# A fused two-layer transformer: embedding by tokens, with weight preparation moved into the experts stage

## The chip, the cores and the metric

The kernel runs on one core of a Trainium2 chip. The metric is the time of one execution in device microseconds (us), as the median of several runs. The engines are TensorE (PE; PEld is its weight load), VectorE (DVE), ScalarE (ACT), GpSimd (POOL) and SyncE (SP), which here only issues DMA transfers. Sixteen DMA engines carry what SyncE and GpSimd issue.

## The reference

32 samples of 114 tokens with 256 features: 37 come from an image (36 patches and a class token), 77 are words.

```python
proj = einsum('bnk,dk->bnd', patches, W) + b            # 36 patches of 768 numbers
h = concatenate([cls, proj], axis=1) + pos_embedding      # 37 rows
h = concatenate([h, take(embeddings, x_txt, axis=0)], axis=1)   # + 77 words = 114 rows
h = h + attn0(layernorm(h))       # 16 heads of 16, causal
h = h + experts(layernorm(h))     # 64 experts of width 32, top 4 by hashed similarity
h = h + attn1(layernorm(h))       # 16 heads of 64, causal
h = h + quant_ffn(layernorm(h))   # gate/up/down, inner width 704, 8-bit fake quantisation
# weights: scale = max(abs(w), axis=1) / 127;  w_q = round(w / scale) * scale
```

## The kernel before

H holds the residual stream for the whole run, [token, sample, feature], with the token as the partition. The stages follow each other as blocks; all engines meet at a block's end: `embed`, `attention` (a0), `scale_weights`, `experts` (f0), `attention` (a1), `quant_ffn` (f1). Every stage from the attention on goes over 16 pairs of samples, one pair a slot: `run_slots` writes out the first and last slot, and loops over the middle ones. Within a slot the order of each engine's work is written by hand; `Banks` assigns shared PSUM banks, from lists of (step, use) for the first, middle and last slots.

`embed` does four things at once.

- Patches: 11 tiles of three samples, 3 x 37 = 111 rows (a row of zeros stands for the class token). PE multiplies (L1804), DVE adds positions into `rows` (L1900), and SyncE copies each sample's 37 rows from `rows` into H (L1772): 32 transfers, each to partitions 0 to 36.
- Words: GpSimd issues one indirect gather of 77 rows per sample (L1781), 32 in all, after `build_consts` has made the constants (L283 to L300). The last constants are `iota` and `sel`, which the experts need.
- Weights of the early stages: chunks of up to 768 columns through a ring of three buffers, split by ACT (L1839) and DVE (L1895) into a high and a low bf16 half. The attention's biases are split in three on three partitions.
- Weights of the quantised network: DVE finds the range per row (L1880), scales and rounds each of 14 tiles (L1847, L1852), PE transposes them (L1795, 36 transposes), ACT copies them to `guT` and `dT` (L1824 to L1830). They are used in the last stage.

At the end SyncE waits for its copies and GpSimd for its gathers.

In the attention a0, GpSimd's slot has four products `scale_rows` (L773; DVE's `inverse` releases them, PE's `turn`, L518, uses them), the low half of a weight piece (L145), and the roots of the layer norm (L341, L343).

In the experts a slot has 16 tiles of 128 hidden columns. For tile t PE computes `down` (six matmuls, L257 to L259) and spreads the gates with `sel` (L1075), ACT takes silu (L1131), DVE multiplies (`weigh`, L1248), ACT rounds to bf16 (L1124), DVE takes the rest (`low_half`, L1254), and PE multiplies up, three tiles later (`up`). PE's spread of tile t waits for `weigh` of tile t-2, as there are two PSUM buffers. GpSimd computes the gates of the next pair (L1160 to L1174), and DVE the hits (L1219 to L1239).

## Time and profile before

| | |
|---|---|
| median of 3 runs | 1583.91 us (1583.81 to 1584.89) |
| profiled execution | 1584.31 us |
| its span in the trace | 1582.5 us |
| mean granted PE clock over the span | 0.925 |
| PE busy | 1389.2 us (88%) |
| DVE busy | 1078.6 us (68%) |
| ACT busy | 967.7 us (61%) |
| POOL busy | 401.8 us (25%) |
| embed | 0 to about 111 us |
| attention a0 | 111 to 444 us |
| scale_weights, start of the experts | 444 to 461 us |
| experts | 461 to 861 us |
| attention a1 | 861 to 1415 us |
| quantised network | 1415 to 1582.5 us |

Times inside the trace count from the span's start. The profiled execution is 1.8 us longer than its span, and 0.4 us longer than the median. A busy PE is not a PE at its peak, and the clock is given as the share of 2.4 GHz.

### The profile page before, as it was taken

The page shows a single profiled execution, that of the slowest core. Times are in us where ns is not written, and L with a number is a line of the kernel's source. Part 1 is how long each engine was busy: PE and PEld are TensorE (multiplying, and loading weights), DVE is VectorE, ACT ScalarE, POOL GpSimd, SP SyncE. Part 2 cuts the span into 40 slices and gives each one's busy share as a digit, 9 for nine tenths or more (in the row PEclk, how much of TensorE's full clock was granted, in tenths as well). Part 3 has the DMA queues.
Part 4 walks back from the last instruction along what each step waited for, and adds up shares of the span by engine and source line. Part 5 has one row for each costly group of instructions (what it writes and reads, how often), then busy time and mean ns, then how long its engine had stood idle before and what let it go on. Part 6 is the DMA issues. An engine that isn't in the chain of part 4 may idle for free. (4 is left out here: it accounts for less than half of the span.)

```text
span 1582.5 us, 40751 instructions
## 1 busy us (share of the span) xinstructions
PE 1389.2 (88%) x14506; PEld 1183.9 (75%) x14506; DVE 1078.6 (68%) x2471; ACT 967.7 (61%) x3419; POOL 401.8 (25%) x444
## 2 busy tenths in 40 slices
PE   3509999999929999999998899999999999956669
PEld 2407888888719999999997788888888888844445
DVE  5407888888627877777775566667767676636887
ACT  1107999999815544544443677777767767725654
POOL 5603444444411111221220132222322222220000
PEclk9759999999959999999999999999999999977865
DMA  6210001100000000000000000000000000000002
GB/s 213 91 45 15 28 27 33 33 27 27 1 14 8 14 13 7 13 13 7 13 7 1 1 2 2 0 0 0 0 0 0 0 0 0 0 1 0 0 24 71
DMA packets 17380, 29.69 MB, mean 19 GB/s; under 512 B 2737, under 2 KB 7919, under 8 KB 17330
## 3 DMA queue, kind: packets, MB, share of 16 engines
q1 hardware_dynamic: 15794, 26.50, 5.4%
q0 software_dynamic: 1536, 2.53, 0.6%
q8 instruction: 30, 0.49, 0.1%
q14 instruction: 20, 0.16, 0.0%
HBM read 24.07 MB, written 3.74 MB: 18 GB/s over the span
## 5 line engine op out<-in xcount | busy, mean ns | idle before, releaser
L1131 ACT ACTIVATE f_silu<-f_psD 128x228 f32<-128x228 f32 x256 | 92.2, 360 | 189.7 <-PE f_psD L259 188.3
L799 DVE TENSOR_REDUCE a_rmax<-a_psS 114x8 f32<-114x912 f32 x128 | 141.7, 1107 | 78.7 <-PE a_psS L506 76.1
L701 ACT ACTIVATE a_E<-a_E,a_exp_scale 114x114 f32<-114x114 f32 x512 | 191.6, 382 | 0.4 <-DVE a_E L805 0.4
L773 POOL TENSOR_TENSOR a_E<-a_E,a_rinv 114x912 f32<-114x912 f32 x64 | 109.3, 1710 | 285.8 <-DVE a_rinv L813 285.8
L833 DVE TENSOR_TENSOR a_qkT_low<-a_psM,a_qkT_high 128x456 f16<-128x456 f32 (+1 forms) x192 | 118.7, 625 | 63.0 <-ACT a_qkT_high L667 53.1
L1248 DVE TENSOR_TENSOR f_hid<-f_silu,f_psW 128x228 f32<-128x228 f32 x256 | 99.8, 390 | 82.2 <-ACT f_silu L1131 65.1
L701 ACT ACTIVATE f_x<-f_x 114x114 f32<-114x114 f32 x512 | 144.1, 290 | 0.0
L257 PE MATMUL f_psU<-f_late_high,f_hid_high 128*114 128x256 bf16 x512 | 141.6, 277 | 0.4 <-DVE H L1268 0.3
L257 PE MATMUL a_psM<-a_xT_high,a_late_high 128*128 128x228 f16 x512 | 136.6, 267 | 4.6 <-DVE a_xT_low L833 4.6
L259 PE MATMUL f_psU<-f_late_high,f_hid_low 128*114 128x256 bf16 x512 | 139.5, 273 | 0.0
L258 PE MATMUL f_psU<-f_late_low,f_hid_high 128*114 128x256 bf16 x512 | 139.5, 273 | 0.0
L773 POOL TENSOR_TENSOR f_x<-f_x,a_rinv 114x912 f32<-114x912 f32 x64 | 108.8, 1710 | 119.6 <-DVE a_rinv L813 119.6
L257 PE MATMUL f_psD<-f_xT_high,f_late_high 128*128 128x228 bf16 x512 | 134.9, 264 | 2.0 <-ACT f_wT L1116 0.5
L259 PE MATMUL a_psM<-a_xT_high,a_late_low 128*128 128x228 f16 x512 | 135.3, 264 | 0.0
L258 PE MATMUL a_psM<-a_xT_low,a_late_high 128*128 128x228 f16 x512 | 135.1, 264 | 0.0
L259 PE MATMUL f_psD<-f_xT_high,f_late_low 128*128 128x228 bf16 x512 | 133.9, 261 | 0.0
L258 PE MATMUL f_psD<-f_xT_low,f_late_high 128*128 128x228 bf16 x512 | 133.7, 261 | 0.0
L693 ACT ACTIVATE a_pT<-a_psT 114x912 f32<-114x912 f32 x128 | 118.2, 924 | 20.4 <-PE a_psT L518 20.0
L667 ACT ACTIVATE a_qkT_high<-a_psM 128x456 f16<-128x456 f32 (+1 forms) x160 | 85.6, 547 | 69.1 <-PE a_psM L259 63.0
L833 DVE TENSOR_TENSOR a_oT_low<-a_psM,a_oT_high 128x228 bf16<-128x228 f32 (+1 forms) x128 | 64.4, 503 | 68.5 <-ACT a_oT_high L685 58.8
L568 PE MATMUL a_psM<-a_pT,a_v 114*32 114x114 f32 (+1 forms) x2048 | 103.7, 269 | 4.8 <-ACT a_pT L693 4.8
L1254 DVE TENSOR_TENSOR f_hid_low<-f_hid,f_hid_high 128x228 bf16<-128x228 f32 x256 | 100.0, 391 | 0.2 <-ACT f_hid_high L1124 0.2
(240 smaller groups left out, 4225.6 us busy)
## 6 DMA issues: line engine op xcount, KB each, us to landing
a_next_piece<-f_late_dram SPq DMA_DIRECT2D x16, 256.0 KB, 2.8
a_after_piece<-a_late_dram SPq DMA_DIRECT2D x16, 256.0 KB, 3.0
f_next_piece<-a_late_dram SPq DMA_DIRECT2D x16, 256.0 KB, 2.7
f_x<-patches_dram SPq DMA_DIRECT2D x11, 333.0 KB, 5.3
out_dram<-H SPq DMA_DIRECT2D x32, 114.0 KB
H<-tok_rows SPq DMA_DIRECT2D x32, 37.0 KB
raw_f_gate<-f_gate_dram SPq DMA_DIRECT2D x1, 768.0 KB, 4.2
raw_f_up<-f_up_dram SPq DMA_DIRECT2D x1, 768.0 KB, 5.7
```

What stands on the lines that cost most here:

```text
L257: pe.matmul(out, ah, bh, start=start, stop=False, skip_group_check=True)
L258: pe.matmul(out, ah, bl, start=False, stop=False, skip_group_check=True)
L259: return pe.matmul(out, al, bh, start=False, stop=stop, skip_group_check=True)
L568: m = pe.matmul(bank[g * ROW:(g + 1) * ROW, b * S:(b + 1) * S], v[q.p0 % 2][d // 2][0:S, HPT * tile + row // ROW, :], pT[d % 2][0:S, 4 * e ...
L693: act.activation(pT[d % 2][0:S], psT[0:S, :, 0:S], ACT.Copy).then_inc(pT_done, 1)
L701: m = act.activation(E[d][0:S, n, :], E[d][0:S, n, :], ACT.Exp, scale=scale, accum_out=rsum[d][0:S, n:n + 1])
L773: pool.tensor_tensor(E[d][0:S], E[d][0:S], rinv[d][0:S, :].unsqueeze(2).to_broadcast([S, 8, S]), ALU.mult).then_inc(scaled, 1)
L799: dve.tensor_reduce(rmax[d % 2][0:S, :], psS[0:S, :, 0:S], AX.X, ALU.max).then_inc(max_done, 1)
L833: dve.tensor_tensor(low, bank[:, 0:width], high, ALU.subtract).then_inc(copied[k], 1)
L1131: act.activation(act_s[j % 2][:].rearrange("p s k -> p (s k)"), psD[j % 2][:, 0:PAIR], ACT.Silu).then_inc(silu_done, 1)
L1248: dve.tensor_tensor(hid[j % 2][:].rearrange("p s k -> p (s k)"), act_s[k][:].rearrange("p s k -> p (s k)"), psW[k][:, 0:PAIR], ALU.mult).t ...
L1254: dve.tensor_tensor(low, hid[j % 2][:].rearrange("p s k -> p (s k)"), high, ALU.subtract).then_inc(hid_low, 1)
```

## The change

Embedding. The patches are laid out by token: nine tiles of four tokens times 32 samples (128 rows), and no row of zeros. Each token's 32 rows go to one partition of H, in one transfer; the class token's rows are made by DVE from its position and written by one more, 37 transfers in all. Positions come from DRAM as one row per (token, sample). There are four PSUM banks instead of two. The weights of the early stages are loaded whole, with no ring. The biases are split on 128 partitions and written as three rows. `iota` is made by PE from a triangle, `sel` by ACT from the identity. Twenty samples' words are gathered here; the other twelve in slots 0 to 2 of the attention a0, with a wait in slot 3. GpSimd's first five slots are written out.

Quantised network. Its weights are loaded at the start of the experts, into the room of f1's x. DVE finds the ranges in the last tile of slot 0. GpSimd multiplies and rounds in six passes over 3072 or 1408 columns in slots 1 to 3, around the gates. PE transposes and ACT copies one of the 14 tiles in each of the first 14 steps of the last slot.

```diff
+MADE = 14
 DUOS = 4
 BIASES = 2 * D + 1024
 MASKED = -3.0e38
 EPS = 1.0e-5
 TOK_K = 768 // P
-TOK_G = 3
+TOK_G = 4
...
+    pool.affine_select(out=tri[:], in_=tri[:], compare_op=ALU.is_gt, fill=0.0, base=0, pattern=[[1, EXPERTS]],
+                       channel_multiplier=-1).then_inc(made, 1)
+
+
+def gather_words(pool, t, H, idx, b):
+
+    return pool.indirect_dma_start(H[NIMG:S, b, :], None, t["emb"],
+                                   bass.IndirectOffsetOnAxis(ap=idx[:, b:b + 1].bitcast(U32), axis=0))
...
+            def gather(p, n):
+                b = EARLY + 4 * p.p0 + n
+                if words and p.i is None and b < B:
+                    words[1](pool, b).then_inc(words[0], 16)
+
             norm.root(pool, Pair(0))
...
                     norm.root(pool, p.shift(1))
+                gather(p, 0)
                 scale_rows(p, 3, back=True)
+                gather(p, 1)
                 scale_rows(p, 0)
+                gather(p, 2)
                 if late and not ended(p):
                     split.low(pool, p, late["split"])
+                gather(p, 3)
+                if words and p.i is None and p.p0 == (B - EARLY) // 4:
+                    pool.wait_ge(words[0], 16 * (B - EARLY))
...
-            run_slots(pool, slot)
+            run_slots(pool, slot, head=5 if words else 1)
...
-    banks = Banks(front, front, front, [])
+    banks = Banks(front, front, front, [(k, ("quant", k)) for k in range(2 * ITILES + KC)])
...
+    spare = f1["x"][:].rearrange("p b d -> p (b d)")
+    rows, width = 2 * ITILES * D, KC * INNER
+    gate_up = spare[:, 0:rows].rearrange("p (m d) -> p m d", d=D)
+    down_rows = spare[:, rows:rows + width].rearrange("p (m d) -> p m d", d=INNER)
+    whole = spare[:, rows + width:rows + width + (rows + width) // 2].bitcast(BF16)
...
+    def quant_tile(k):
+        if k < 2 * ITILES:
+            return gate_up_q[:, k, :], IROWS[k % ITILES], D
+        return down_q[:, k - 2 * ITILES, :], P, INNER
...
+            for dst, src in ((gate_up[:, 0:ITILES], t["f1_gate"]), (gate_up[:, ITILES:2 * ITILES], t["f1_up"]),
+                             (down_rows, t["f1_down"])):
+                sp.dma_start(dst, src).then_inc(f1_in, 16)
...
+                elif use[0] == "quant":
+                    pe.wait_ge(quant_done, 1)
+                    src, r, width = quant_tile(use[1])
+                    out = bank[:, :].bitcast(BF16)
+                    for j in range((width + P - 1) // P):
+                        cols = min(P, width - j * P)
+                        m = pe.transpose(out[0:cols, j * P:j * P + r], src[0:r, j * P:j * P + cols], identb[0:r, 0:r])
...
+                elif use[0] == "quant":
+                    src, r, width = quant_tile(use[1])
+                    o = psM[k][:, :].bitcast(BF16)
+                    if use[1] < 2 * ITILES:
+                        which, n = use[1] // ITILES, use[1] % ITILES
+                        m = act.activation(f1["guT"][:, which, :, n * P:n * P + r],
+                                           o[:, 0:KC * P].rearrange("p (c r) -> p c r", r=P)[:, :, 0:r], ACT.Copy)
+                    else:
...
+            def quantize(n):
+
+                if n == 1:
+                    pool.wait_ge(quant_step, 2)
+                    pool.tensor_tensor(gate_up[:], gate_up[:], wrecip[:, 0:2 * ITILES].unsqueeze(2).to_broadcast([P, 2 * ITILES, D]),
+                                       ALU.mult).then_inc(quant_step, 1)
+                elif n == 2:
+                    pool.tensor_tensor(down_rows, down_rows, wrecip[:, 2 * ITILES:].unsqueeze(2).to_broadcast([P, KC, INNER]),
+                                       ALU.mult).then_inc(quant_step, 1)
+                elif n == 3:
+                    pool.wait_ge(quant_step, 4)
...
+                elif n == 4:
+                    pool.tensor_scalar(spare[:, rows:rows + width], spare[:, rows:rows + width], ROUND, None,
+                                       ALU.add).then_inc(quant_step, 1)
+                elif n == 5:
+                    pool.wait_ge(quant_step, 6)
+                    pool.tensor_scalar(whole[:, 0:rows], spare[:, 0:rows], ROUND, None, ALU.subtract).then_inc(quant_step, 1)
+                elif n == 6:
+                    pool.tensor_scalar(whole[:, rows:rows + width], spare[:, rows:rows + width], ROUND, None,
...
+                    if p.i is None and not p.first:
+                        quantize(2 * p.p0 - 1)
...
-
-            run_slots(pool, slot)
+                    if p.i is None and not p.first:
+                        quantize(2 * p.p0)
+
+            run_slots(pool, slot, head=5)
...
+            def weight_scales():
+                n = 2 * ITILES
+                dve.memset(wrange[:], 1.0).then_inc(quant_step, 1)
+                dve.wait_ge(quant_step, 1)
+                dve.wait_ge(f1_in, 48)
+                for k in (0, ITILES):
+                    last = k + ITILES - 1
+                    dve.tensor_reduce(wrange[:, k:last], gate_up[:, k:last, :], AX.X, ALU.max, apply_absolute_value=True)
+                    dve.tensor_reduce(wrange[0:IROWS[-1], last:last + 1], gate_up[0:IROWS[-1], last, :], AX.X, ALU.max,
+                                      apply_absolute_value=True)
+                dve.tensor_reduce(wrange[:, n:n + KC], down_rows, AX.X, ALU.max, apply_absolute_value=True).then_inc(range_done, 1)
+                dve.wait_ge(range_done, 1)
+                dve.tensor_scalar(f1["scale"][:], wrange[:], 1.0 / QMAX, None, ALU.mult).then_inc(range_done, 1)
+                dve.wait_ge(range_done, 2)
+                dve.reciprocal(wrecip[:], f1["scale"][:]).then_inc(quant_step, 1)
+
             def slot(p):
                 for t in range(NT):
+                    if p.first and t == NT - 1:
+                        weight_scales()
...
+                    idx = f1["dT"][0:NTXT].rearrange("p a n -> p (a n)").bitcast(I32)[:, 0:B]
...
+    NT = (NIMG - 1) // TOK_G
     W = sb("tok_W", [P, TOK_K, D], F32)
-    pos = sb("tok_pos", [TOK_G * NIMG, D], F32)
-    add = sb("tok_add", [TOK_G * NIMG, D], F32)
-    rows = sb("tok_rows", [TOK_G * NIMG, NT, D], F32)
-    idx = sb("tok_idx", [NTXT, B], I32)
+    pos = sb("tok_pos", [P, NT + 1, D], F32)
+    add = sb("tok_add", [P, 2, D], F32)
+    rows = sb("tok_rows", [P, NT, D], F32)
+    tri = sb("tri", [EXPERTS, EXPERTS], F32)
...
+    weights = []
     for name, pair in reversed(split):
         flat = [x[:].rearrange("p a n -> p (a n)") for x in pair]
         src = t[name].rearrange("p a n -> p (a n)")
-        n = src.shape[1]
...
+        weights.append((src, sb("raw_" + name, [P, src.shape[1]], F32), flat, sem("in_" + name)))
...
         def _(sp):
-            sp.dma_start(idx[:], t["idx"]).then_inc(idx_in, 16)
-            for n, q in quant.items():
...
+            sp.dma_start(idx, t["idx"]).then_inc(idx_in, 16)
...
+
+            def patch(n):
+                sp.dma_start(patches[:, n].rearrange("p k n -> p (k n)"), t["patches"][n]).then_inc(patches_in[n], 16)
+
+            patch(0)
+            patch(1)
+            sp.dma_start(biases[:], t["a0_biases"]).then_inc(bias_in, 16)
             sp.dma_start(pos[:], t["tok_pos"]).then_inc(pos_in, 16)
             sp.dma_start(add[:], t["tok_add"]).then_inc(pos_in, 16)
-            sp.dma_start(whole, t["a0_biases"]).then_inc(bias_in, 16)
+            for n in range(2, NT):
+                patch(n)
+                if n - 2 < len(weights):
+                    src, raw, _, raw_in = weights[n - 2]
+                    sp.dma_start(raw[:], src).then_inc(raw_in, 16)
+            for k in range(3):
+                sp.wait_ge(bias_step, 2 + 2 * k)
+                sp.dma_start(a0["biases"][k:k + 1, :], parts[k][:]).then_inc(bias_rows, 16)
             for name, dst in plain:
                 sp.dma_start(dst, t[name]).then_inc(plain_in, 16)
+
+            sp.wait_ge(pos_done, 2)
+            sp.dma_start(H[0:1, :, :], pos[0:B, NT, :]).then_inc(tokens_in, 16)
+            for n in range(NT):
+                sp.wait_ge(rows_done, n + 1)
+                for k in range(TOK_G):
+                    token = 1 + TOK_G * n + k
+                    sp.dma_start(H[token:token + 1, :, :], rows[k * B:(k + 1) * B, n, :]).then_inc(tokens_in, 16)
+            sp.wait_ge(plain_in, 16 * len(plain))
+            sp.wait_ge(bias_rows, 48)
+            sp.wait_ge(tokens_in, 16 * NIMG)
+
...
+            pool.wait_ge(idx_in, 16)
+            for b in range(early):
+                gather_words(pool, t, H, idx, b).then_inc(words_in, 16)
+            pool.wait_ge(words_in, 16 * early)
...
+        def _(pe):
+            pe.wait_ge(W_in, 16)
+            for n in range(NT):
+                pe.wait_ge(patches_in[n], 16)
+                if n >= 4:
+                    pe.wait_ge(rows_done, n - 3)
+                for k in range(TOK_K):
+                    m = pe.matmul(ps[n % 4][:, 0:D], patches[:, n, k, :], W[:, k, :], start=(k == 0), stop=(k == TOK_K - 1))
+                m.then_inc(proj_done, 1)
+            pe.wait_ge(made, MADE)
+            pe.matmul(psI[:, :], c["ones"][0:EXPERTS, :], tri[:, :], start=True, stop=True).then_inc(iota_done, 1)
+
...
+            act.wait_ge(made, MADE)
+            for half in range(2):
+                part = slice(half * EXPERTS, (half + 1) * EXPERTS)
+                act.activation(c["sel"][part].rearrange("p j (q r) -> p (j q) r", r=EDIM),
+                               c["identb"][part, part].unsqueeze(2).to_broadcast([EXPERTS, EXPERTS, EDIM]), ACT.Copy)
+            for (src, raw, flat, raw_in), a, b in chunks:
+                act.wait_ge(raw_in, 16)
+                act.activation(flat[0][:, a:b], raw[:, a:b], ACT.Copy).then_inc(high_done, 1)
+            act.wait_ge(iota_done, 1)
...
+            dve.tensor_tensor(pos[:, 0:NT, :], pos[:, 0:NT, :], add[:, 0:1, :].to_broadcast([P, NT, D]), ALU.add).then_inc(
+                pos_done, 1)
+            dve.tensor_tensor(pos[0:B, NT, :], pos[0:B, NT, :], add[0:B, 1, :], ALU.add).then_inc(pos_done, 1)
+            dve.wait_ge(pos_done, 2)
...
+                    dve.wait_ge(proj_done, n + 1)
+                    dve.tensor_tensor(rows[:, n, :], ps[n % 4][:, 0:D], pos[:, n, :], ALU.add).then_inc(rows_done, 1)
                 if n < len(chunks):
-                    if n >= RING:
-                        sp.wait_ge(low_done, n - RING + 1)
-                    sp.dma_start(raw[n % RING][:, 0:chunks[n][3]], chunks[n][0]).then_inc(raw_in[n % RING], 16)
-
-            for n, (b, g) in enumerate(tiles):
-                sp.wait_ge(rows_done, n + 1)
...
-                    sp.dma_start(H[0:NIMG, b + k, :], rows[k * NIMG:(k + 1) * NIMG, n, :]).then_inc(images_in, 16)
...
-            build_consts(pool, c, made)
-            pool.wait_ge(idx_in, 16)
-            for b in range(B):
-                pool.indirect_dma_start(H[NIMG:S, b, :], None, t["emb"],
-                                        bass.IndirectOffsetOnAxis(ap=idx[:, b:b + 1].bitcast(U32), axis=0)).then_inc(words_in, 16)
-            pool.wait_ge(words_in, 16 * B)
```

## Rows read from the trace of the kernel before

**Rows 1.** Page: PE's busy tenths in 40 slices of the span.
```profile
PE   3509999999929999999998899999999999956669
```

**Rows 2.** Stretches: us, busy PE, PEld, DVE, ACT, POOL, PE clock, DMA share, GB/s.
```profile
80.00:90.00 10.00, 0.00 (x0) 0.00 (x0) 0.00 (x0) 0.00 (x0) 0.00 (x0) 0.50 0.07 23
```

**Rows 3.** Timeline of SyncE's queue from 40 us: start, us, instruction.
```profile
49.48 53.97 SPq L1772 DMA_DIRECT2D H<-tok_rows  x32
111.06 0.34 SPq L125 DMA_DIRECT2D a_next_piece<-f_late_dram  x1
```

**Rows 4.** Waits of SyncE: us in total, times, longest.
```profile
SPq L1774 <- DMA H<-tok_rows: 7.1, 1, 7.1
...
SPq L1541 <- DMA out_dram<-H: 2.0, 1, 2.0
```

**Rows 5.** Timeline of GpSimd in the embedding; gathers are DMA_INDIRECT, 32 in all.
```profile
15.13 0.18 POOL L285 IOTA iota<- 128x64 f32 x1 [11.59 <-issue]
...
16.54 4.94 POOL L300 TENSOR_SCALAR_AFFINE_SELECT sel<-sel 128x2048 bf16<-128x2048 bf16 x2
...
21.83 1.29 POOL L1781 DMA_INDIRECT H<-emb_dram,tok_idx  x1 [0.35 <-POOL sel L300]
...
68.59 1.57 POOL L1781 DMA_INDIRECT H<-emb_dram,tok_idx  x1 [0.30 <-issue]
```

**Rows 6.** DMA from 1 to 21 us: GB/s in 40 slices, and the total.
```profile
GB/s 0 19 197 98 295 332 393 442 418 442 416 417 428 428 417 442 381 332 149 47 185 136 375 364 246 257 283 289 238 295 266 272 355 393 335 112 80 68 82 75
DMA packets 2196, 5.40 MB, mean 270 GB/s; under 512 B 603, under 2 KB 953, under 8 KB 2196
```

**Rows 7.** Timeline of PE: the first and the second patch tile.
```profile
22.27 5.39 PE L1804 MATMUL tok_ps<-tok_W,f_x 128*111 128x256 f32 x12
...
27.61 2.79 PE L1804 MATMUL tok_ps<-tok_W,f_x 128*111 128x256 f32 x12
```

**Rows 8.** Waits of GpSimd that end with no releaser (issue), one of five.
```profile
POOL f_vareps L341 <- issue: 9.5, 1, 9.5
```

**Rows 9.** Timeline of GpSimd and PE in slot 1 of the attention a0.
```profile
155.86 1.71 POOL L773 TENSOR_TENSOR f_x<-f_x,a_rinv 114x912 f32<-114x912 f32 x1 [5.73 <-DVE a_rinv L813]
...
158.64 3.38 POOL L773 TENSOR_TENSOR f_x<-f_x,a_rinv 114x912 f32<-114x912 f32 x2
...
161.58 0.95 PE L518 MATMUL a_psT<-ident,f_x 114*114 114x114 f32 x8
```

**Rows 10.** DVE's range reductions: ns min/median/max, first and last start.
```profile
L1880 DVE TENSOR_REDUCE wrange<-raw_f_gate x6: 405/410/419, 9.1 to 10.8; 128x1 f32<-128x256 f32 x5, 64x1 f32<-64x256 f32 x1
...
L1880 DVE TENSOR_REDUCE wrange<-raw_f_down x2: 873/874/875, 13.0 to 13.8; 128x1 f32<-128x704 f32 x2
```

**Rows 11.** Experts: a slot's stretch (columns as rows 2), then a tile's timeline.
```profile
611.00:635.10 24.10, 23.93 (x227) 22.38 (x225) 18.73 (x61) 11.93 (x36) 4.47 (x10) 1.00 0.04 11
...
500.30 0.26 PE L1075 MATMUL f_psW<-f_wT,sel 128*128 128x228 bf16 x1
...
500.95 0.39 DVE L1248 TENSOR_TENSOR f_hid<-f_silu,f_psW 128x228 f32<-128x228 f32 x1 [0.27 <-ACT f_silu L1131]
...
501.26 0.39 DVE L1254 TENSOR_TENSOR f_hid_low<-f_hid,f_hid_high 128x228 bf16<-128x228 f32 x1
...
501.64 0.26 PE L1075 MATMUL f_psW<-f_wT,sel 128*128 128x228 bf16 x1
```

**Rows 12.** Groups by line: GpSimd's product (busy, mean ns | idle before).
```profile
L773 POOL TENSOR_TENSOR f_x<-f_x,a_rinv 114x912 f32<-114x912 f32 x64 | 108.8, 1710 | 119.6 <-DVE a_rinv L813 119.6
```

**Rows 13.** Timeline of DVE in the embedding, beside rows 5.
```profile
17.28 1.92 DVE L1887 TENSOR_TENSOR tok_pos<-tok_pos,tok_add 111x256 f32<-111x256 f32 x1 [2.08 <-DMA tok_add<-tok_add_dram]
19.24 2.39 DVE L1847 TENSOR_SCALAR f_x<-raw_f_gate,wrecip 128x256 f32<-128x256 f32 x1
...
21.99 0.35 DVE L1847 TENSOR_SCALAR f_x<-raw_f_gate,wrecip 128x256 f32<-128x256 f32 x1
```

**Rows 14.** PE's weight loads for the quantised network's transposes: ns min/median/max.
```profile
L1795 PEld LDWEIGHTS tok_ps<-identb,a_late_low x36: 92/98/152, 22.1 to 71.5; 128*128 128x128 bf16 x30, 64*128 64x128 bf16 x4, 128*64 128x64 bf16 x2
```

264 lines of the change are left out of this document (76 added, 188 removed).

## The prediction

> **What bounds the kernel now.** I read first the page's slices of 39.6 us: nearly all show TensorE busy for nine tenths, but the first three for 3, 5 and 0 [rows 1]. So the start, the embedding, is the stage that TensorE doesn't bound. Next the table of busy time by stretch: from 80 to 90 us no engine computes at all, and the DMA engines are busy for a share of 0.07, moving 23 GB/s [rows 2]; 0.07 of sixteen engines is one engine. The order of SyncE's queue says what that is: the 32 copies of patch rows into H begin at 49.48 and take 53.97 us to issue; the attention's first load is issued at 111.06 [rows 3]. The waits of SyncE add 7.1 us for the copies still queued after the last issue [rows 4]. So the embedding ends when one DMA engine has carried 32 copies of 37 KB, at about 110.6 us; the pace undisturbed is 1.65 us a copy (37.9 KB at 23 GB/s). PE, DVE and ACT have nothing left at 80 us [rows 2], and GpSimd issued its last gather by 70.2 [rows 5]. Later, the experts run with PE busy for 23.93 of 24.10 us [rows 11]: whatever makes PE wait there costs time one for one.
>
> **The embedding after the change.** Three things must end: loads and copies on SyncE's queue, the tiles on PE, 20 gathers on GpSimd.
>
> Loads: 2.3 MB of the quantised network's weights leave, and patches (9 x 384 KB), positions (1280 KB), weights (1824 KB), tok_W (768 KB) and 272 KB of small ones remain, 7.78 MB. Before, uninterrupted slices moved 416 to 442 GB/s, but the mean over 20 us was 270 [rows 6]. At 350 GB/s from 1.5 us the loads are through at 24 us; the six short transfers after them put the first token copy at 26 us.
>
> Tiles: PE's first tile takes 5.39 us at the low clock, the next 2.79 [rows 7]. With tok_W and tile 0 there by 6 us, nine end at 6 + 5.4 + 8 x 2.8 = 34 us. DVE's sums of 0.4 us and ACT's copies hide under that. The iota matmul and copy follow at once.
>
> Gathers: GpSimd stood 11.59 us before its iota for a reason that the trace calls issue, then made `sel` in 4.94 us, and began to gather at 21.83 [rows 5]. Without `sel`'s 4.94 us and its memset the gathers start near 16 us. I don't credit the 11.59 us: the same kind of wait stands before a plain TENSOR_TENSOR after another kind of instruction (9.5 us) [rows 8], so I expect it in front of the first affine_select. 32 gathers began over 46.8 us, 1.51 us apart; 20 need 30 us, so the last lands at 16 + 30 + 2 = 48 us.
>
> Copies: 37 of 32 rows of 1 KB. A copy's 32 source rows lie in 32 partitions, its destination in one. What one costs, no row shows. From below: the issue alone, 0.34 us [rows 3], with the step between issues 0.45. From above: the same kind of row on one engine, 32/37 of 1.65 us = 1.43. The fastest slice is 442 GB/s over sixteen engines [rows 6], 27.6 each: one engine's share carries 32 KB in 1.19 us. I think that the write side of the one partition takes no more than what one engine delivers, whatever number of engines send, and take 1.30, between 1.19 and 1.43. End: 26 + 37 x 1.30 + 2.0 (landing [rows 4]) = 76.1 us, later than gathers (48) and tiles (34). The stage gains 110.6 - 76.1 = 34.5 us.
>
> The Trainium skill, DMA: Bandwidth & Descriptors, "Why a DMA increments its semaphore by 16 and not by 1", says that a transfer spreads over the largest number up to 16 that divides both sides' slowest dimension; by that rule, the trace agrees (37 has no divisor), and 32 rows would get all sixteen, which alone would give my rival A. The skill's SBUF — State Buffer, "Door 1: The DMA port swizzle", speaks against it: partitions share ports of about 27 GB/s, and partitions 0 to 3 have one between them. By its figure a copy takes 1.2 us and the embedding would end at 72.4 us, the forecast 3.7 us lower. No row here shows a transfer into one partition.
>
> **The attention's twelve gathers.** Each takes GpSimd some 1.3 us plus a step of 0.3 [rows 5], in slots 0 to 2. Two fit into its idle time before the first product of a slot (5.73 us). The other two push `scale_rows(p, 1)` from 158.64 to about 161.8, its end to 163.5; PE transposes that result at 161.58 [rows 9]. So a delay of up to 1.9 us where nothing behind it gives way. The slots keep other work on PE, so I take 0.5 us a slot, 1.5 in all, between 0 and 6. The wait for the gathers in slot 3 comes a slot after the last was issued and costs nothing.
>
> **The weights in the experts.** The three loads (2.3 MB) are issued 45 us before use and hide.
>
> (a) `weight_scales` holds DVE in the last tile of slot 0. Reductions of 256 and 704 columns take 410 and 874 ns [rows 10], that is 0.145 us + 1.04 ns a column: 2 x 1.47 + 2 x 0.41 + 1.60, with three small ones 6.2 us. PE's spread of tile g is at 500.30 and needs the product of tile g-2; a tile takes 1.34 us, the product starts 0.65 after its spread and takes 0.39 [rows 11]. DVE's slack is 2 x 1.34 - 0.65 - 0.39 = 1.6 us. PE stands for 6.2 - 1.6 = 4.6 us; I take 4.5.
>
> (b) Six passes on GpSimd over 3072 or 1408 columns. By the attention's product, 1710 ns for 912 columns [rows 12], the multiplications take 5.8 and 2.6 us; the additions lie between affine_select's 1.2 ns a column (4.94 us for two of 2048) and that, 3.7 to 5.8 and 1.7 to 2.6. GpSimd has the time, it idles most of a slot. But DVE doesn't get past it: in the embedding a DVE sum of two SBUF tiles took 1.92 us where it ended with GpSimd's first pass over `sel`, and a TENSOR_SCALAR 2.39 us instead of the 0.35 of its next, ending with the second [rows 13]. DVE's `low_half` in the experts has two SBUF inputs, once per tile. A pass of length G holds it for about G - 0.7. After `low_half` at 501.26 the slack to PE's need is 2.3 us, so PE waits G - 3.0: 2.8 us for the first pass, 0.7 for each long addition, nothing for short ones. With DVE's other work pushed along, 5 us; the bounds are 0 (no lock) and 8.4 us, plus 2.4 for each of three stalls that drops PE's clock for a tile [rows 7]: 16.
>
> The Trainium skill, SBUF — State Buffer, "Who interferes with whom", says that a DVE instruction with two SBUF inputs and a GpSimd one that reads SBUF exclude each other for a whole instruction; by that, and the trace agrees, nothing hides these passes, and what hides them in a sum of idle time (0 us) isn't to be had.
>
> (c) In the last slot PE transposes 36 more tiles. Weight loads of them take 98 ns at the median [rows 14], so 3.5 us; by columns against a 228-column step of 0.10 us it is 2.1; I take 3.0, up to 5 with the gaps. ACT's twelve copies and four larger ones lie in its idle half (11.93 busy of 24.10 us [rows 11]).
>
> **Sum.** -34.5 + 1.5 + 4.5 + 5.0 + 3.0 = -20.5 us. The profiled execution took 1584.3 us (span 1582.5); that gives 1563.8, and 0.4 less against the median of 1583.91: 1563.5 us. Everything after the experts is unchanged.
>
> **Rivals.** The forecast, one partition's write side sets the copies' pace: 0.58. Its own range is 1552 (1.19 us a copy, no lock) to 1577 (1.43, most of the stalls).
> A: sixteen engines really share a copy and it costs only its issue, 26 + 37 x 0.45 + 2 = 45 us; then the gathers end the stage at 48, a gain of 62.6 against 14 of price: 1535. For it: sixteen engines reached 442 GB/s. Against: no transfer of before aims at one partition. 0.22. Should the 11.59 us vanish with the iota, it would be 1532; in the forecast it would change nothing, since copies end last.
> B: the change doesn't speed a copy: 1.65 us each, end 89, gain 21.6, less 14: 1576. 0.08.
> C, the other side: sixteen engines get in each other's way at one partition, and a copy costs more than before. It decides from 1.85 us a copy on (26 + 37 x 1.85 + 2 = 96.5, just 14 us before 110.6). At 2.4 us the stage ends at 117 and the time is 1604. Nothing in the trace excludes it; against it speaks that engines write whole rows at full rate into single partitions in every load. 0.12.
>
> **Numbers.** About 0.2% (3 us) can be told from no change here. Faster 0.88 (forecast, A and B), slower 0.10, same 0.02, where C is mild. The range 1533 to 1578 holds A, B and the forecast's own, and leaves out C and the tails.
>
> **What would show it.** Right: copies about 1.3 us apart, DMA at 25 GB/s after 50 us, the attention's first load near 77 us, gathers starting near 16; a DVE hole of 6 us at the end of slot 0 of the experts, `low_half` of up to 5 us in slots 1 to 3, a last slot 3 us longer. Wrong: SyncE free by 50 us (A); copies over 1.85 us (C); `low_half` steady at 0.39 us beside GpSimd's passes, which takes 5 us off.

## The result and the profile after

The changed kernel takes 1575.46 us (median of five runs, 1571.25 to 1581.95) against 1584.89 us (1583.81 to 1588.21): a ratio of 0.9941, 95% interval [0.9912, 0.997]. Five further rounds gave 1575.34 against 1585.05 us, 0.9945 [0.9929, 0.9962]. So it is faster by 9.4 us (0.6%), inside my range, where 20.5 us were forecast.

The table sets the stages of both profiles side by side, each from its first instruction (the attention's first norm statistics, `a_stats`; the range reduction `wmax` behind it; the norm statistics of the experts, `f_stats`; the first and the last product `f_hid`). "After, again" is a second profile of the changed kernel.

| stage | before | after | after, again | forecast of the difference |
|---|---|---|---|---|
| embed, up to the first `a_stats` | 111.1 | 59.9 | 57.2 | -34.5 |
| attention a0, to `wmax` | 333.0 | 339.8 | 336.0 | +1.5 |
| scale_weights, to `f_stats` | 7.8 | 7.6 | 7.9 | 0 |
| start of the experts, to the first `f_hid` | 24.5 | 26.2 | 25.0 | 0 |
| experts, first to last `f_hid` | 381.2 | 422.5 | 422.6 | +12.5 |
| everything behind | 724.9 | 724.2 | 723.9 | 0 |
| span | 1582.5 | 1580.2 | 1572.6 | -20.5 |

Both sides of the sum came out larger than forecast: the embedding gave 51 to 54 us and the experts took 41 back.

The embedding. Rows of SyncE's queue after, to be held against [rows 3]: start, duration, and how many transfers a row groups.

```profile
17.95 0.63 SPq L1851 DMA_DIRECT2D H<-tok_pos  x1
18.62 25.44 SPq L1856 DMA_DIRECT2D H<-tok_rows  x36
59.89 0.34 SPq L128 DMA_DIRECT2D a_next_piece<-f_late_dram  x1
```

SyncE's waits in that stretch (total, times, longest), against [rows 4]:

```profile
SPq L1859 <- DMA H<-tok_rows: 14.6, 1, 14.6
SPq L1856 <- DVE tok_rows L1914: 1.4, 2, 1.1
```

The last copy is issued at 18.62 + 25.44 = 44.1 and SyncE waits 14.6 us more, to 58.7. So from the first issue on 36 copies took 40.1 us, 1.11 us each, and not 1.30; in the second profile (19.30 to 56.4) it is 1.03. That still has the end of the loads in it, as stretches of 2 us show (columns as in [rows 2]):

```profile
20.00:22.00 2.00, 2.00 (x11) 1.76 (x10) 1.14 (x2) 2.00 (x4) 1.39 (x3) 1.00 1.06 371
22.00:24.00 2.00, 2.00 (x11) 1.77 (x10) 2.00 (x6) 1.79 (x4) 1.70 (x2) 1.00 1.25 228
24.00:26.00 2.00, 2.00 (x11) 1.77 (x10) 2.00 (x4) 0.00 (x0) 1.39 (x3) 1.00 1.52 52
```

The loads fill the engines to about 23 us, and in the trace's DMA records the first 1 KB packets of the 37 copies move at 22.7 us and the last at 56.3 (22.3 and 54.6 in the second profile). The pace of a copy is thus 0.91 and 0.87 us. GpSimd's rows after, against [rows 5]:

```profile
13.71 1.24 POOL L290 TENSOR_SCALAR_AFFINE_SELECT ident<-ident 128x128 f32<-128x128 f32 x1 [11.75 <-issue]
16.36 1.29 POOL L302 DMA_INDIRECT H<-emb_dram,f_dT  x1 [0.25 <-issue]
17.96 0.97 POOL L302 DMA_INDIRECT H<-emb_dram,f_dT  x1 [0.30 <-issue]
19.23 0.97 POOL L302 DMA_INDIRECT H<-emb_dram,f_dT  x1 [0.30 <-issue]
```

The stall of 11.75 us stands in front of the first affine_select, as expected, and gathering starts at 16.36. The gathers are 1.27 us apart, not 1.51. By stretches of 10 us:

```profile
10.00:20.00 10.00, 10.00 (x43) 8.64 (x43) 3.40 (x3) 3.83 (x3) 5.44 (x7) 1.00 1.02 402
20.00:30.00 10.00, 10.00 (x48) 8.81 (x47) 6.45 (x13) 3.79 (x7) 7.56 (x9) 1.00 1.19 161
30.00:40.00 10.00, 3.48 (x17) 2.70 (x15) 0.85 (x2) 0.22 (x1) 7.56 (x9) 0.78 1.15 85
40.00:50.00 10.00, 0.00 (x0) 0.00 (x0) 0.00 (x0) 0.00 (x0) 1.80 (x2) 0.50 1.14 91
```

Loads run at 402 GB/s, and the copies are issued behind them from 18.6 us on, with no gap. From 30 to 50 us the engines' share is 1.15 and 1.14, as much as under the loads, although they move only 85 and 91 GB/s: a packet stays long in its engine. A copy's 1 KB packets take 0.16 to 0.27 us on average in each stretch of 2 us from 28 to 54. In [rows 2] one engine was busy (0.07).

The experts. DVE's copy of `sim` (the similarities) stands once in each slot, in tile 7. Before, the distance between those of two slots was 24.0 to 24.2 us throughout. After, the first five are 36.7, 35.0, 36.6, 26.6 and 24.1: 38.4 us more in four intervals. The waits of PE from 433 to 580 us name who holds it:

```profile
PE f_psM L1069 <- DVE f_xn L347: 18.2, 4, 7.0
PE f_psW L1111 <- DVE f_hid L1325: 5.8, 4, 3.2
PE f_psM L1093 <- DVE f_wparts L1316: 3.0, 3, 1.0
```

That is 27 us, 3.2 of them behind the range reductions. What DVE did around the first GpSimd pass, in DVE's timeline after:

```profile
463.08 0.39 DVE L1331 TENSOR_TENSOR f_hid_low<-f_hid,f_hid_high 128x228 bf16<-128x228 f32 x1
464.06 5.72 DVE L347 TENSOR_SCALAR f_xn<-H,f_mv,f_rstd 114x256 f32 x2 [0.59 <-POOL f_rstd L341]
469.70 0.38 DVE L1325 TENSOR_TENSOR f_hid<-f_silu,f_psW 128x228 f32<-128x228 f32 x1
497.29 8.40 DVE L347 TENSOR_SCALAR f_xn<-H,f_mv,f_rstd 114x256 f32 x2
520.87 3.20 DVE L150 SCALAR_TENSOR_TENSOR a_late_low<-f_next_piece,f_scale_now,a_late_high 128x512 f32 x1 [0.31 <-ACT a_late_high L141]
```

And GpSimd's passes beside them, in its own timeline:

```profile
464.00 5.30 POOL L1229 TENSOR_TENSOR f_x<-f_x,f_wrecip 128x3072 f32<-128x3072 f32 x1
485.22 2.69 POOL L1232 TENSOR_TENSOR f_x<-f_x,f_wrecip 128x1408 f32<-128x1408 f32 x1
497.23 8.00 POOL L1236 TENSOR_SCALAR f_x<-f_x 128x3072 f32<-128x3072 f32 x1
520.28 3.91 POOL L1238 TENSOR_SCALAR f_x<-f_x 128x1408 f32<-128x1408 f32 x1
```

The pair of `rows` (L347), 0.41 us each in the quiet slots, lasts until the pass ends: the pass starts at 464.00 and runs to 469.30, the pair ends at 469.78. PE's transposes wait for just this pair. The instruction I had named as the victim, `low_half` (L1331), is never longer than 0.41 us in these slots. Three stretches of 6 us, with PE's busy time first and the granted clock third from the end:

```profile
464.00:470.00 6.00, 1.72 (x10) 1.07 (x8) 5.94 (x3) 0.36 (x1) 5.30 (x2) 0.78 0.01 1
470.00:476.00 6.00, 5.93 (x30) 4.96 (x30) 3.11 (x9) 1.58 (x4) 0.00 (x0) 0.51 0.01 3
500.00:506.00 6.00, 0.26 (x2) 0.26 (x3) 6.00 (x4) 0.00 (x0) 5.22 (x1) 0.77 0.00 0
506.00:512.00 6.00, 5.94 (x37) 4.88 (x37) 3.37 (x10) 2.25 (x7) 0.00 (x0) 0.66 0.00 0
```

PE stands, and then works at a clock of 0.51 or 0.66: 5.93 x 0.49 = 2.9 us lost in the second row, 2.0 in the fourth, 2.8 in the like row of the third long pass (542 to 548), about 9 us with the smaller ones. 27 of standing and 9 of clock are all but 2 of the 38.4 us.

### The profile page after: what moved, and what is told of

It is laid out like the page before. It is cut to its first block and busy times, and to the rows that moved or that the text cites. A ratio compares the mean times of both kernels' runs of the same rounds, so it can differ in the third digit from the quotient of the medians.

```text
span 1580.2 us, 40596 instructions
## 1 busy us (share of the span) xinstructions
PE 1389.7 (88%) x14484; PEld 1185.1 (75%) x14484; DVE 1083.1 (69%) x2430; ACT 972.4 (62%) x3422; POOL 421.7 (27%) x449
## 5 line engine op out<-in xcount | busy, mean ns | idle before, releaser
L1325 DVE TENSOR_TENSOR f_hid<-f_silu,f_psW 128x228 f32<-128x228 f32 x256 | 99.6, 389 | 90.5 <-ACT f_silu L1180 73.2
L1173 ACT ACTIVATE f_hid_high<-f_hid 128x228 bf16<-128x228 f32 x256 | 98.7, 386 | 34.7 <-DVE f_hid L1325 33.6
## 6 DMA issues: line engine op xcount, KB each, us to landing
raw_a_qk<-a_qk_dram SPq DMA_DIRECT2D x1, 1024.0 KB, 12.3
```

The source lines that it names most:

```text
L1173: act.activation(hid2[j % 4][0][:].rearrange("p s k -> p (s k)"), hid[j % 2][:].rearrange("p s k -> p (s k)"), ACT.Copy).then_inc(hid_high, 1)
L1325: dve.tensor_tensor(hid[j % 2][:].rearrange("p s k -> p (s k)"), act_s[k][:].rearrange("p s k -> p (s k)"), psW[k][:, 0:PAIR], ALU.mult).t ...
```

## The experiments

Each experiment gives its median and range and, behind them, the ratio of its runs to those of the kernel before in the same group, with a 95% interval. The runs of a group were made together, in five rounds on one chip. The first four ran together.

### The changed kernel again

No edit.

> The changed kernel once more, unaltered. Its five runs spread over 10 us, 1571.3 to 1582.0, and the profiled one was the slowest. If the stalls in the experts are fixed by the program, the span from the first to the last product f_hid in the experts is again 422.5 us within 1.5, and the spread comes from another stage, which this profile shows against the first. Rival: the stalls depend on where a GpSimd pass meets a DVE instruction and on the clock afterwards; then the experts themselves differ by 3 us or more between the two profiles.

Measured: 1575.34 us, 0.9945 [0.9929, 0.9962]. The experts took 422.6 us against 422.5, slot for slot within 0.1: the stalls belong to the program. The two profiles differ by 7.6 us in their spans: 2.7 in the embedding, 3.8 in a0, 1.2 at the start of the experts. In a0 they part in the fourth stretch of 10 us (busy times, then clock, DMA share and GB/s), shown first of the first profile, then of this one:

```profile
89.90:99.90 10.00, 7.30 (x66) 5.56 (x68) 5.17 (x12) 4.34 (x20) 6.05 (x6) 0.69 0.22 63
```

```profile
87.20:97.20 10.00, 8.96 (x122) 7.21 (x120) 7.75 (x17) 8.13 (x27) 7.27 (x7) 1.00 0.23 71
```

PE's clock is 0.69 here in one execution and 1.00 in the other, which has a milder dip (0.83) one stretch earlier. PE also waits 2.7 us for GpSimd's product in that slot and not 1.0 (L516), and from there to the like wait of the next slot it is 23.8 us against 20.7. So the spread of the runs comes at least in part from such a wait and where the dip behind it falls.

### All gathers in the embedding

```diff
-EARLY = 20
+EARLY = 32
...
-                                  words=(words_late, lambda pool, b: gather_words(pool, t, H, idx, b)))
+                                  words=None)
```

> All 32 gathers stand in the embedding again, none in the attention. Theory G: the attention's 6.8 us come from the twelve gathers, and in the embedding the other twelve hide, since the last would be issued at 16.4 + 32 x 1.27 = 57 us and the copies end at 59.3. Then the attention's first load stays at 59.9 (within 1.5), a0 takes 333 to 334 us instead of 339.8, and the time falls by 6, to about 1569.5. Rival G2: gathers and copies take each other's engines; the first load comes at 62 to 66 and the gain is under 3. Rival G3: the 6.8 us are PE's clock after the short embedding, and a0 still takes 338 or more.

Measured: 1578.61 us (1574.55 to 1580.35), 0.9955 [0.9942, 0.9969]: 3.3 us slower than the changed kernel by the medians, where I expected 6 faster. a0 took 334.8 us, 1.2 less than in the second profile. But the embedding ended at 62.5: GpSimd issued its last gather at 56.67, and SyncE, whose own copies were through at about 54.4 (43.4 + 11.0), waited 7.7 us for the block's end. Copies did not get slower, so G2's reason is not the one; the gathers simply end last, some 5.4 us after the last issue, where I had allowed 2. The twelve gathers cost more in the embedding than in the attention. In this a0 PE stands idle no longer than in the kernel before, 14.8 us in both, and a0 is still 1.8 us longer than the 333.0 of before: busy time at the low clock lost 10.0 us against 7.9 (sums of busy time x (1 - clock) over stretches of 1 us).

### The passes on ACT

```diff
+            def quantize(p, k):
+                if p.i is not None or p.p0 not in (1, 2) or k >= 2 * ITILES + KC:
+                    return
...
+                if p.p0 == 1:
+                    act.wait_ge(quant_step, 2)
+                    act.activation(raw, raw, ACT.Identity, bias=c["round"][:, 0:1], scale=wrecip[:, k:k + 1]).then_inc(quant_step, 1)
+                else:
+                    act.wait_ge(quant_step, 3 + k)
+                    m = act.activation(whole_k, raw, ACT.Identity, bias=back[:, 0:1])
```

> The six GpSimd passes are replaced by 28 ACT instructions, one in each of 14 steps of slots 1 and 2 (scale and add in one, subtract in the other); ranges and transposes stay. Theory L: a GpSimd pass shuts DVE out of its instructions between SBUF tiles for the whole pass, and PE stands for it. Then slots 1 to 3 take 24.1 to 24.6 us each, the experts from first to last f_hid take 381.2 + 4.5 (ranges) + 3 (transposes) + 1 = 390 us instead of 422.5, and the time falls by 32 to about 1543. Rival L2: only the waits for gates behind the long passes and the ranges cost; then DVE's instructions are long again beside any other engine's passes and the experts stay above 400 us, the time above 1555.

Measured: 1542.99 us (1541.35 to 1546.56), 0.9739 [0.9726, 0.9752]; the experts took 390.1 us. Both numbers are those of theory L. In this kernel's timeline `rows` is 0.41 us in every slot, and ACT's additional work is small:

```profile
L347 DVE TENSOR_SCALAR f_xn<-H,f_mv,f_rstd x12: 406/409/416, 430.4 to 556.7; 114x256 f32 x10, 114x256 f32<-114x256 f32 x2
```

```profile
L1197 ACT ACTIVATE f_x<-f_x,round,f_wrecip 128x256 f32<-128x256 f32 (+1 forms) x14 | 9.0, 641 | 0.0
L1200 ACT ACTIVATE f_x<-f_x,f_back 128x256 bf16<-128x256 f32 (+1 forms) x14 | 7.7, 551 | 0.0
```

16.7 us on ACT replace 31.8 us on GpSimd, and 32.4 us come off the time. Of PE's waits only 3.2 us for `f_hid` (behind the ranges) and 0.9 for the hits are left.

### Distant tokens

```diff
-                    token = 1 + TOK_G * n + k
+                    token = 1 + n + NT * k
```

(with patches and positions laid out on the host in that order)

> The four tokens of a tile are 9 apart instead of neighbours (n, n+9, n+18, n+27), so that copies that follow each other go to distant partitions; nothing else differs. Theory P: copies are held by the write side that neighbouring partitions have in common; then distant ones overlap and a copy takes 0.45 to 0.7 us instead of 1.09, SyncE's wait for them ends at 38 to 47 us, and then the gathers (last issued at 42) end the stage: the first attention load comes at 45 to 48 instead of 59.9 and the time falls by 12 to 15, to about 1562. Rival P2: it is one partition alone, or the sixteen engines' cost of a descriptor, that takes 1.09 us; then nothing changes, 1.05 to 1.13 us a copy, and the time stays at 1575 within 3.

Measured: 1563.22 us (1561.92 to 1569.61), 0.9862 [0.9847, 0.9876]: 12.1 us less than the changed kernel. The attention's first load came at 47.69. SyncE's queue and its wait:

```profile
19.46 24.51 SPq L1856 DMA_DIRECT2D H<-tok_rows  x36
```

```profile
SPq L1859 <- DMA H<-tok_rows: 2.2, 1, 2.2
```

Its stretch from 30 to 40 us:

```profile
30.00:40.00 10.00, 4.00 (x19) 3.15 (x17) 0.85 (x2) 0.22 (x1) 7.56 (x9) 0.85 0.59 130
```

The copies are now held by their issue: 24.51/36 = 0.68 us each (waits of 1.9 us for the tiles included), and the last lands 2.2 us after it. That stretch moves more with less busy DMA engines, 130 GB/s at a share of 0.59 against 85 at 1.15. The order of the destinations alone made that difference, so what held the copies was something that neighbouring partitions share. A copy's 1 KB packets now take 0.05 to 0.06 us after 36 us. The block ends 1.2 us after SyncE's last copy, when the gathers are through. The Trainium skill, SBUF — State Buffer, "Door 1: The DMA port swizzle", says that four neighbouring partitions (0 to 3, 4 to 7 and so on) reach SBUF by one port of about 27 GB/s; that copies 9 partitions apart overlap agrees with it. The figure doesn't: the changed kernel's 32 KB in 0.87 to 0.91 us are 36 to 38 GB/s, more than one such port has. The measurement decides; that the copies into one group of four overlap with those into the next is possible, and not shown.

The next four ran together on another occasion.

### GpSimd's passes in pieces

```diff
+                for k in range(first, last):
...
+                    size = (D if gate else INNER) // cut
+                    for a in range(0, size * cut, size):
+                        x, y = src[:, a:a + size], dst[:, a:a + size]
+                        if n <= 2:
+                            pool.tensor_tensor(x, x, wrecip[:, k:k + 1].to_broadcast([P, size]), ALU.mult).then_inc(quant_step, 1)
```

> GpSimd's six passes are cut into 48 instructions of 256 or 352 columns, in the same places and order; everything else is as in the changed kernel. Theory L (a GpSimd instruction shuts DVE out until it ends): DVE waits for one piece of 0.45 to 0.9 us at a time, less than the slack, so slots 1 to 3 lose 1 to 3 us each instead of 10 to 12; first to last f_hid in the experts falls from 422.5 to 392 to 400 us and the time to about 1550. Rival L3 (GpSimd keeps the port through a chain of instructions, or it is the total of its work that slows DVE): 412 us or more, time above 1564.

Measured: 1550.75 us (1544.78 to 1552.31), 0.9766 [0.9749, 0.9783]; the experts took 392.3 us. GpSimd works longer than before, and PE hardly waits. GpSimd's groups, then a stretch of DVE's timeline during the first chain of twelve pieces (462.89 to 470.77):

```profile
L1242 POOL TENSOR_SCALAR f_x<-f_x 128x256 f32<-128x256 f32 (+1 forms) x16 | 15.2, 976 | 0.0
L1244 POOL TENSOR_SCALAR f_x<-f_x 128x256 bf16<-128x256 f32 (+1 forms) x16 | 15.2, 975 | 0.0
L1240 POOL TENSOR_TENSOR f_x<-f_x,f_wrecip 128x256 f32<-128x256 f32 (+1 forms) x16 | 11.8, 769 | 0.0
```

```profile
462.96 1.32 DVE L347 TENSOR_SCALAR f_xn<-H,f_mv,f_rstd 114x256 f32 x2 [0.59 <-POOL f_rstd L341]
464.19 0.38 DVE L1325 TENSOR_TENSOR f_hid<-f_silu,f_psW 128x228 f32<-128x228 f32 x1
466.11 0.85 DVE L1331 TENSOR_TENSOR f_hid_low<-f_hid,f_hid_high 128x228 bf16<-128x228 f32 x1
```

With 42.2 us of GpSimd in 48 instructions the experts take 30.3 us less than with 31.8 us in six, and the median is 24.6 us lower. That settles between L and L3: it is the length of one instruction, not the sum. Instructions with two SBUF inputs (L1331) or an f32 tensor_scalar from SBUF to SBUF (L347) are stretched to as much as 0.85 and 0.70 (the pair to 1.32); those that read PSUM (L1325) keep 0.38 to 0.39. The Trainium skill, SBUF — State Buffer, "Who interferes with whom", says that DVE and GpSimd share one pair of ports, which whoever issues first holds for a whole instruction, and that a tensor_scalar on DVE can want that pair as well as an instruction with two SBUF inputs; the runs agree, L347 included, which my prediction had not counted among the victims although a TENSOR_SCALAR is held in its own [rows 13].

### The ranges spread over a slot

```diff
-                    if p.first and t == NT - 1:
-                        weight_scales()
+                    if p.first:
+                        weight_range(t)
```

> weight_scales is spread: one reduction of a tile after each step of slot 0 of the experts, the reciprocals at the end; the GpSimd passes stay. If the block of 5.5 us on DVE costs what sticks out of DVE's slack of 1.6 us a tile, and PE's clock after the stall, the reductions of 0.4 and 0.9 us hide and the experts lose 4 to 7 us: 422.5 to 416 to 418.5, time about 1570. Rival: the block's stall is covered by what follows (the GpSimd pass begins 3.7 us later and holds DVE anyway), and less than 2 us comes back.

Measured: 1575.14 us (1570.45 to 1577.85), 0.9934 [0.9919, 0.995]. The experts took 418.2 us, 4.4 less: the block's price. The median shows nothing of it. In this profile 2.2 us more than in the second profile of the changed kernel stand in front of the first `f_hid`, where GpSimd's wait called issue before `f_vareps` is 12.2 instead of 10.0 us, and a0 took 338.9. The first interval of `sim` copies shows 32.2 us instead of 36.7.

### Three edits together, and tile transfers

The first has distant tokens, passes on ACT and spread reductions; the second adds:

```diff
-                for k in range(TOK_G):
-                    token = 1 + n + NT * k
-                    sp.dma_start(H[token:token + 1, :, :], rows[k * B:(k + 1) * B, n, :]).then_inc(tokens_in, 16)
+                sp.dma_start(H[1 + n:NIMG:NT, :, :], rows[:, n, :]).then_inc(tokens_in, 16)
```

> Three edits together: tokens of a tile 9 apart, passes on ACT in 28 instructions, reductions spread over slot 0. If they add up: 1575.3 - 12.1 (copies) - 32.4 (passes) - 5 (reductions) = 1526, within 3. The experts take 385 us from first to last f_hid (381.2 + 3 of transposes + 1). Rival: the reductions' cost was partly counted in the passes' and little is left, 1530.

> As the kernel with the three edits, and a tile's four tokens go in one transfer of 128 rows to four partitions 9 apart: 10 transfers instead of 37. With distant tokens SyncE's issuing set the pace (0.68 us a copy, 24.5 us in all, its last at 44.0). Theory I: one issue for a tile costs under 2 us, the copies end with the tiles near 37, and the gathers (last issued at 42, landed at 45) end the stage: first attention load at 46 to 47 instead of 47.7, time 1 to 2 us less. Rival: a transfer of 128 rows costs as much to issue as four of 32, 2.7 us, and nothing changes; or the rows now go at a slower pace and the stage gets longer than 49.

Measured: 1533.25 us (0.9675 [0.9663, 0.9688]) and 1531.58 us (0.9671 [0.9658, 0.9683]). The three edits fell 7 us short of their sum. The experts took 387.8 us instead of 385: slot 0 lost 2 us more at its end, where DVE has the hits and the reductions in the same tiles. Against the second profile of the changed kernel a0 (337.9 us) and the start of the experts (26.8) are 1.9 and 1.8 us longer, and the embedding gave 9.8 us and not 12.1. With tile transfers the first attention load came at 46.57; SyncE's last issue was at 35.3, and the copies landed at 44.1, later than my 37; the block ended 2.2 us later, with the gathers. Whether the step in the time is real, these two medians don't tell.

The last four ran together.

### One transfer for four neighbours

```diff
-                    sp.dma_start(H[token:token + 1, :, :], rows[k * B:(k + 1) * B, n, :]).then_inc(tokens_in, 16)
+                sp.dma_start(H[token:token + TOK_G, :, :], rows[:, n, :]).then_inc(tokens_in, 16)
```

> The changed kernel with one transfer of 128 rows for a tile's four neighbouring tokens in place of four of 32: 10 transfers instead of 37, to the same partitions. Theory P (neighbouring partitions share one write side of about 30 GB/s): 128 KB a tile takes 4 x 1.09 = 4.4 us as before, the copies end at 58 to 60 us, the time stays at 1575 within 2. Rival: the number of transfers cost time, as it did a little with distant tokens; then the copies end before 52 us and the time falls by 6 or more.

Measured: 1570.34 us (1567.98 to 1571.4), 0.9905 [0.989, 0.9919]. By the medians of the two groups that is 5.0 us less than the changed kernel, by the ratios 6.3; the copies' end is outside both expectations.

```profile
18.66 24.20 SPq L1855 DMA_DIRECT2D H<-tok_rows  x9
```

```profile
SPq L1858 <- DMA H<-tok_rows: 11.1, 1, 11.1
```

The copies end at 54.0, 128 KB in 35.3/9 = 3.9 us, against 4.1 to 4.4 for four copies of 32 KB (all from the first issue on). With the same kind of transfer to distant partitions they ended at 44.1. So most of the pace is the neighbourhood, and some 2 to 5 us (58.7 and 56.4 against 54.0) belong to the kind of transfer. That is not its number alone: from 40 to 50 us the DMA share is 0.29, where it was 1.14 with 36 copies, so fewer engines are busy as well. Which of the two it is, I did not measure.

### The passes change places

```diff
                     if p.i is None and not p.first:
-                        quantize(2 * p.p0 - 1)
+                        quantize(2 * p.p0)
                     gates(p.shift(1))
                     if p.i is None and not p.first:
-                        quantize(2 * p.p0)
+                        quantize(2 * p.p0 - 1)
```

(the waits between the passes moved accordingly)

> The passes change places: the short one of a slot before the gates, the long one behind them; same work, same instructions. In the changed kernel PE stood G - 1.0 us for a pass of length G in front of the gates. Theory L (what counts is the pass's length, wherever it meets DVE): short ones in front cost 1.7, 2.9 and 2.9 us of PE, long ones behind hold the weight piece's low half for G - 1.4: 3.9, 6.6 and 6.6; the sum 24.6 us is that of the changed kernel, and the experts take 420 to 424 us. By the slack of the prediction (PE waits G - 3.0 where DVE is ahead) the long ones behind the gates would cost 2.3, 5 and 5: 5 us less, 416 to 418.

Measured: 1576.92 us (1573.67 to 1579.43), 0.9949 [0.9937, 0.9961]; the experts took 421.2 us. DVE's timeline, one short and one long pass, and PE's waits from 440 to 560 us:

```profile
492.37 4.21 DVE L347 TENSOR_SCALAR f_xn<-H,f_mv,f_rstd 114x256 f32 x2
511.88 6.33 DVE L150 SCALAR_TENSOR_TENSOR a_late_low<-f_next_piece,f_scale_now,a_late_high 128x512 f32 x1 [0.31 <-ACT a_late_high L141]
```

```profile
PE f_psW L1111 <- DVE f_hid L1325: 14.8, 4, 4.2
PE f_psM L1069 <- DVE f_xn L347: 6.9, 3, 2.8
```

The total is as theory L has it, its parts aren't. Behind the gates PE stood at most 4.2 us for a pass of length G = 8.1, so G - 3.9; of the 14.8 us, 3.2 are the ranges', and the 11.6 left are near the 12.3 that my slack of 3.0 gives. In front of the gates it stood 2.8 us for a pass of 3.8, G - 1.0. So the slack exists where the held instruction is the weight piece's low half, which no tile needs, and not where it is `rows`, for which PE waits itself. The total hardly fell (1.4 us) although PE stood some 5 us less. Most of that went to the clock: PE was busy about 120 us in the first five slots against 118, and lost 13.7 us at a low clock against 10.5 (same sums over stretches of 1 us).

### Thinned reductions, and sixteen early samples

Both build on the kernel with tile transfers. The first puts nine reductions into slot 0 and five into slot 1, and ACT's passes into slots 2 and 3; the second also changes:

```diff
-EARLY = 20
+EARLY = 16
```

> As the kernel with tile transfers, the reductions thinned out: nine in steps 1 to 9 of slot 0, five in steps 4 to 8 of slot 1, clear of the steps in which DVE has the hits; ACT's passes in slots 2 and 3. Slot 0 lost 2.2 us at its end there (26.2 from the copy of sim to the next, against 24.1): PE waited 1.35 and 0.84 us for the hits. If that is the crowding, slot 0 takes 24.2 to 24.6, first to last f_hid 386 us, the time about 1530. Rival: it only moves into slot 1.

> As the one with thinned reductions, and 16 samples' words in the embedding, 16 in the attention (four slots). Gathers then end at 39, and with fewer of them the tiles' copies should land at 40 to 42 instead of 44.1; the first attention load at 43, a0 1.1 us longer: 2 to 3 us less, about 1527.5. Rival: copies land at 44 as before and the four gathers cost 1.1 us in the attention: 1 us more.

Measured: 1528.95 us (1527.82 to 1531.7), 0.9655 [0.9642, 0.9667], and 1527.03 us (1526.41 to 1529.59), 0.9638 [0.9625, 0.965]. With thinned reductions the intervals are 24.1, 24.0, 24.4 and 24.6 us, and the experts 384.8 us from first to last `f_hid`: of the 41.3 us that the changed kernel had lost there, 3.6 are left, 2.9 of them the transposes. With sixteen early samples the copies landed at 43.1, the first attention load came at 43.58 instead of 46.3, and a0 took 339.3 instead of 337.5; the two ratios' intervals overlap, so whether the time fell with it isn't shown. The last kernel is 48 us faster than the changed one.

## Why the prediction was wrong

**What bounds the kernel: right.** The embedding ended with SyncE's copies, and what made PE wait in the experts cost one for one.

**The embedding: right in kind, -51 to -54 us instead of -34.5.** Two terms were off. The start (26 us): the loads ran at 402 GB/s and not 350, and the copies followed them with no gap, their rows moving from 22.3 to 22.7 us on, 3 to 4 us earlier. The copies (1.30 us, 48 us for 37): 0.87 to 0.91, below even the 1.19 of my lower end, 14 to 16 us less. One copy thus gets more than the 27.6 GB/s of one engine's share, by which I had bounded it. That the write side sets their pace was right; but the distant tokens show that it isn't one partition's, as I had it, since neighbours already were different partitions. GpSimd's stall and the gathers' start at 16 were right. Rival A's issue of 0.45 us was too low as well: where issue is the bound it took 0.68. B and C are out, though the measured 1575 us lie next to B's 1576: the time alone would have named the wrong cause. For the gathers I had allowed 2 us from the last issue to the end; it took 5.4, which decides nothing here and ends the stage in the kernels with faster copies.

**The twelve gathers: +1.5 forecast, +3.0 and +6.8 in two profiles.** The mechanism was the one named: PE's transposes wait for the product that the gathers push back. PE's waits in the first 89 us of a0, second profile:

```profile
PE a_psT L516 <- POOL f_x L771: 3.4, 3, 1.2
```

Per slot that is 1.1 us and not 0.5. What the first profile has on top is longer waits (5.1 us in this row) and the clock dip. With no gather in a0 it is still 1.8 us longer than before, so the two totals also hold what the low clock happened to cost; the waits of 3.4 to 5.1 us are the nearer measure.

**(a) The ranges: right in size.** The block lasts from 454.89 to 460.42, and spreading it gave 4.4 us; forecast 4.5. But PE stood 3.2 us, not 4.6; where nothing else disturbs (the passes on ACT) the low clock behind it costs another 1.5, 5.24 us busy at 0.72.

**(b) The six passes: the step that failed, +5.0 forecast, +32.5 measured** (422.6 - 390.1), twice my upper bound of 16. The lock was right; these steps behind it were not:

- "the additions lie between affine_select's 1.2 ns a column and that": they took 8.00 and 3.9 us, 2.6 to 2.8 ns a column, where a multiplication takes 1.73. A bound taken from another instruction was no bound, and the sum went by its low end, 3.7 us.
- "After `low_half` at 501.26 the slack to PE's need is 2.3 us, so PE waits G - 3.0": I had placed the pass behind `low_half`. But the code issues the long passes right behind the norm's root, and what stands next on DVE is `rows` (L347), which that root has just released and for which PE waits in the same tile. There the slack is 1.0 to 1.2: PE stood 4.3, 6.8 and 7.0 us (18.2 in four waits) where 2.8, 0.7 and 0.7 were forecast.
- "nothing for short ones": the short passes come behind the gates, just when DVE takes the low half of the weight piece (L150), 0.75 us alone and 2.6 to 3.2 us beside a pass, in DVE's fullest tiles. The third of them alone made its interval 26.6 us.
- The clock: three drops for a tile were in the bound and not in the sum. They came, each 2 to 3 us; with smaller ones and the ranges' own it is 9 to 10 us in all.

**(c) The transposes: right.** From the last `sim` copy to the last `f_hid` 36.0 us after, 33.1 before: +2.9, forecast 3.0.

That the time lies inside the range is luck: 17 to 19 us too little gain in the embedding and 29 us too little price in the experts offset each other in large part. The range of the forecast itself was also misadded at its lower end: 1.19 us a copy and no lock give about 1554 by its own terms, not 1552. Open is why the wait called issue in front of `f_vareps` is 9.5 us before and between 10.0 and 12.2 in the later kernels, which moves the time by up to 3 us, and why the clock's dip in a0 is longer in one execution than in another.

## What to carry to other kernels

An engine's idle time is no room for a long instruction if it shuts another engine out: ask which instruction of the victim comes next after the release, and what waits for that. Cut such work to pieces shorter than the slack, or give it to an engine that shares nothing; here ACT did it for next to nothing. When many small transfers go to single partitions, order them so that followers aren't neighbours.

## What the hardware showed unexpectedly

GpSimd's tensor_scalar with one input costs more than its two-input product: 8.00 us against 5.30 for 3072 columns. A piece of 256 columns takes 0.89 us on average against 0.69, so that all pieces together are dearer than the whole passes (42.2 us against 31.8); how much of that is waiting for DVE isn't shown. Beside the pieces, a DVE instruction that reads one operand from PSUM keeps its 0.38 us. ACT did scale and rounding of 256 columns in 0.59 us.

32 KB into one partition took 0.87 to 0.91 us when the next one is a neighbour, and when it is 9 away, no more than the 0.68 us from one issue to the next. The sign of it in the profile is a DMA share near 1 with few GB/s.
